# Second expert layer by input halves, an earlier warm-up, and the last row block shared by two engines

**Profile.** How to read it: one execution, slowest core, us unless ns; L and a number is a source line. 1 busy time by engine, 2 the same in 40 slices (tenths; PEclk the granted TensorE clock), 3 DMA queues, 4 the chain that set the end, 5 groups by cost and what they waited for, 6 DMA issues and landing times.

```text
span 374.8 us, 6901 instructions
## 1 busy us (share of the span) xinstructions
PE 332.5 (89%) x1767; PEld 260.6 (70%) x1767; DVE 272.2 (73%) x683; ACT 236.5 (63%) x547; POOL 80.5 (21%) x130
## 2 busy tenths in 40 slices
PE   0970089999999999999999999998599999999996
PEld 0860054468688687786877868843499999999995
DVE  0898877247998889988889898946646666666671
ACT  1585185259787795886968959446355565556553
POOL 3000000001343212032120320221522433433310
PEclk9996579999999999999999999999989999999999
DMA  5999919899999999999999999440001111111111
GB/s 159 368 414 424 413 21 289 308 314 333 403 327 337 414 361 369 402 334 411 371 383 366 369 403 342 161 169 0 0 21 25 30 28 25 25 28 28 24 25 30
DMA packets 32549, 86.69 MB, mean 231 GB/s; under 512 B 14480, under 2 KB 14992, under 8 KB 30864
## 3 DMA queue, kind: packets, MB, share of 16 engines
q1 hardware_dynamic: 31408, 82.77, 60.5%
q0 software_dynamic: 1120, 3.67, 2.8%
HBM read 82.24 MB, written 4.19 MB: 231 GB/s over the span
## 4 chain that ended last, share of the span: by engine, by line
PE 80%; DVE 9%; issue 3%; ACT 3%; POOL 2%; DMA 1%; SPq 1%; POOLq 0%; DVEq 0%; ACTq 0%
PE banks L1127 22%; PE banks L1091 11%; PE banks L1093 11%; PE banks L1092 11%; PE banks L1070 7%; PE banks L1079 6%; PE banks L1138 5%; DMA xm<-x 1%; POOL ga L429 1%; DVE sc L739 1%; PE banks L996 1%; PE banks L1048 1%; PE banks L1114 1%; ACT adj_hi L525 1%; DVE adj_lo L836 1%
## 5 line engine op out<-in xcount | busy, mean ns | idle before, releaser
L836 DVE TENSOR_TENSOR adj_lo<-raw,adj_hi 128x1024 fp32r<-128x1024 f32 x98 | 116.6, 1228 | 30.2 <-ACT adj_hi L525 28.3
L525 ACT ACTIVATE adj_hi<-raw 128x1024 fp32r<-128x1024 f32 x98 | 102.5, 1065 | 40.9 <-DMA raw<-adj_t 28.3
L617 ACT ACTIVATE work<-banks,f_w 128x128 f32<-128x128 f32 x160 | 58.8, 368 | 45.5 <-PE banks L1127 36.3
L1091 PE MATMUL banks<-adj_hi,xt_hi 128*128 128x512 f32 x196 | 80.5, 411 | 0.4 <-DVE adj_lo L836 0.4
L1093 PE MATMUL banks<-adj_hi,xt_lo 128*128 128x512 f32 x196 | 76.5, 390 | 0.0
L1092 PE MATMUL banks<-adj_lo,xt_hi 128*128 128x512 f32 x196 | 76.3, 389 | 0.0
L940 DVE TENSOR_TENSOR f_w<-weff,ws 128x1028 f32<-128x1028 f32 x40 | 49.2, 1235 | 28.4 <-ACT work L617 27.9
L461 POOL COPY f_h<-raw 128x128 f32 x80 | 37.0, 492 | 62.1 <-PE banks L1127 56.4
L1127 PE MATMUL banks<-work,f_w 128*128 128x128 f32 x320 | 46.7, 290 | 0.9 <-ACT work L617 0.5
L1127 PE MATMUL banks<-f_h,f_w 128*128 128x128 f32 x320 | 43.2, 279 | 3.1 <-POOL f_h L461 3.1
L1127 PEld LDWEIGHTS banks<-work,f_w 128*128 128x128 f32 x320 | 39.1, 192 | 8.3 <-ACT work L617 8.3
(11 more groups left out here) (186 smaller groups left out, 351.0 us busy)
## 6 DMA issues: line engine op xcount, KB each, us to landing
raw<-adj_t SPq DMA_DIRECT2D x112, 512.0 KB, 6.4
weff<-wr_t SPq DMA_DIRECT2D x4, 2056.0 KB, 27.2
raw<-adj_t SPq DMA_DIRECT2D x8, 1024.0 KB, 8.2
out_t<-rl SPq DMA_DIRECT2D x80, 32.0 KB, 1.4
xr<-x POOLq DMA_DIRECT2D x8, 256.0 KB, 7.4
xm<-x SPq DMA_DIRECT2D x4, 512.0 KB, 6.8
x2t_dram<-x2t_out POOLq DMA_DIRECT2D x6, 256.0 KB, 6.8
x2t<-x2t_dram SPq DMA_DIRECT2D x1, 1536.0 KB, 6.8
```

Of the source, the lines that this page charges most:

```text
L525: nc.scalar.activation(adj_hi[:, part_of(par, h), :], unit[h % RING], ACT.Copy).then_inc(hi_made, 1)
L617: nc.scalar.activation(dst[:, k * P:(k + 1) * P], bank[first + k][:, 0:P], ACT.Relu, bias=weights[:, at:at + 1]).then_inc(made, 1)
L836: V.tensor_tensor(adj_lo[:, at, :], unit[h % RING], adj_hi[:, at, :].bitcast(F32), ALU.subtract).then_inc(lo_made, 1)
L1091: T.matmul(bank[par][:, :], xt_hi[:, t, :], hi, start=(t == 0), stop=False)
```

**Timings so far.**

| | us, or share |
|---|---|
| median of 3 runs | 378.17 (376.89 to 378.90) |
| profiled execution: its own time | 376.28 |
| its span | 374.8 |
| TensorE busy, share of the span | 332.5 (89%) |
| VectorE busy | 272.2 (73%) |
| ScalarE busy | 236.5 (63%) |
| GpSimd busy | 80.5 (21%) |
| mean granted TensorE clock, share of full speed | 0.966 |
| granted clock from 44 to 52 of the span | 0.50 |

**Task.**

```python
# graph layer on layernorm(x)
h = proj(mobius_matvec(weight, x))            # row factors: norms, artanh, tanh
h = proj(mobius_add(h, proj(expmap0(bias))))
support_t = adj @ logmap0(h)                  # 4096 x 4096 x 128
h = proj(expmap0(support_t))
xt = relu(logmap0(h));  x = x + proj(expmap0(xt))

# expert network on layernorm(x), 64 groups of 64 tokens, one of 16 experts each
h = relu(flat @ Wi.T + bi)                    # 128 -> 256
for l in range(2):
    h = relu(h @ Ws[l].T + bs[l] + routed(h, Wr[l], br[l]) + h)
x = x + h @ Wo.T + bo
```

**Modification.** Four things. TensorE's dummy matmuls, eight instead of nine, wait for `fn_asked` (the last request for logarithms in the row factors) and the wait for `gains_ready` comes after them. The last block's rows are transposed into two banks; ScalarE squares them from one while VectorE takes the ReLU and its squares from the other, and the tanh is asked for before the reciprocal and taken one piece earlier. The last block's layernorm, transposes, copies and `h0` pieces go by halves of 256 tokens on two engines, and the weights of slots 0 and 1 are summed ahead of the pipeline. The second expert layer loops over the halves of its input outside and waits for each one.

```diff
-H0_ON_DVE = (0, 1, 2, 3, 4, 14)
+H0_PARTS = 2 * BLOCKS + 2
+H0_ON_DVE = (0, 1, 2, 3, 4, 14, 16)
...
+        def h0_at(n):
+            if n < KH * (BLOCKS - 1):
+                return n % KH, slice(n // KH * ROWS, (n // KH + 1) * ROWS)
+            j = (n - KH * (BLOCKS - 1)) // KH
+            return n % KH, slice(N - ROWS + j * ROWS // 2, N - ROWS // 2 + j * ROWS // 2)
...
# GpSimd, gather of slot 0
-                        for n in range(KH * BLOCKS - KH, KH * BLOCKS):
+                        for n in range(H0_PARTS - 2, H0_PARTS):
                             h0_waits(pool, n)
...
# ScalarE (h0_half becomes h0_part, with the tokens of h0_at)
             support(BLOCKS - 1, 1)
-            squares(BLOCKS - 1, 1, work[:, 0, :])
-            relu_squares(BLOCKS - 1, work[:, 0, :])
+            act.wait_ge(last_rows, 2)
+            act.wait_ge(norms_asked, BLOCKS - 1)
+            for q in range(TILES):
+                ins = nc.scalar.activation(sq[:, 0, q * D:(q + 1) * D], bank[3][:, q * D:(q + 1) * D], ACT.Square,
+                                           accum_out=ga[:, 0, q:q + 1])
+            ins.then_inc(rows_squared, 1)
             copy_xnt(BLOCKS - 2)
             copy_x2t(BLOCKS - 2, x2t[:, N - 2 * ROWS:N - ROWS])
             for n in range(KH * (BLOCKS - 1)):
-                if n == 8:
+                if n == 7:
                     tanh(BLOCKS - 1)
                 if n not in H0_ON_DVE:
-                    h0_half(n)
-            copy_xnt(BLOCKS - 1)
-            for n in range(KH * (BLOCKS - 1), KH * BLOCKS):
+                    h0_part(n)
+            act.wait_ge(ln_turned, BLOCKS)
+            nc.scalar.activation(xnt[:, N - ROWS:N - ROWS // 2], bank[4][:, 0:ROWS // 2], ACT.Copy).then_inc(xnt_copied, 1)
+            for n in range(KH * (BLOCKS - 1), H0_PARTS):
                 if n not in H0_ON_DVE:
-                    h0_half(n)
+                    h0_part(n)
             copy_x2t(BLOCKS - 1, x2t[:, N - ROWS:N])
...
# VectorE, post step 1
-                    chained(V.tensor_scalar(g[10], g[9], MIN_NORM, None, ALU.max))
-                    V.reciprocal(g[12], g[10]).then_inc(tanh_asked, 1)
+                    V.tensor_scalar(g[10], g[9], MIN_NORM, None, ALU.max).then_inc(tanh_asked, 1)
                     dve.wait_ge(tanh_asked, b + 1)
+                    chained(V.reciprocal(g[12], g[10]))
...
# VectorE after the blocks
             normalise(BLOCKS - 2, 0)
-            dve.wait_ge(native_used, BLOCKS)
-            for n in range(2):
-                h0_half(n)
+            dve.wait_ge(last_rows, 1)
+            V.tensor_scalar(work[:, 0, :], bank[1], 0.0, None, ALU.max).then_inc(relu_made, 1)
+            dve.wait_ge(relu_made, BLOCKS)
+            for q in range(TILES):
+                rows = work[:, 0, q * D:(q + 1) * D]
+                ins = V.scalar_tensor_tensor(out=rl[:, q * D:(q + 1) * D], in0=rows, scalar=1.0, in1=rows,
+                                             op0=ALU.mult, op1=ALU.mult, accum_out=ga[:, 1, q:q + 1])
+            ins.then_inc(relu_squared, 1)
             post(BLOCKS - 1, 1, 0)
-            for n in range(2, 5):
-                h0_half(n)
+            for n in range(5):
+                h0_part(n)
             post(BLOCKS - 1, 1, 1, work[:, 0, :])
...
             post(BLOCKS - 1, 1, 2, work[:, 0, :])
             post(BLOCKS - 1, 1, 3, work[:, 0, :])
...
-            normalise(BLOCKS - 1, 1)
-            h0_half(KH * (BLOCKS - 1))
+            dve.wait_ge(half_used, (BLOCKS - 1) * HALVES)
+            expert_weights(first_values[0][0], 0)
+            dve.wait_ge(rstd_ready, BLOCKS)
+            for q in range(TILES):
+                V.tensor_scalar(ln_out[:, q * D:(q + 1) * D], xr[:, 1, q, :], mv_b[:, q, 0:1], rstd_b[:, q, :],
+                                ALU.subtract, ALU.mult).then_inc(last_ln, 1)
+            dve.wait_ge(last_turned, 1)
+            V.tensor_copy(xnt[:, N - ROWS // 2:N], bank[1][:, 0:ROWS // 2]).then_inc(last_xnt, 1)
+            h0_part(14)
+            h0_part(16)
+            dve.wait_ge(gathered, 2)
+            expert_weights(first_values[1][0], 1)
...
# TensorE
+            pe.wait_ge(fn_asked, 3)
+            keep_warm(8)
             pe.wait_ge(gains_ready, 1)
-            keep_warm(9)
             blocks(pe, block_step, peeled=4)
-            rows_of_block(BLOCKS - 1, 1)
+            pe.wait_ge(support_copied, BLOCKS)
+            for to in (1, 3):
+                for q in range(TILES):
+                    mm = T.transpose(bank[to][:, q * P:(q + 1) * P], work[:, 1, q * P:(q + 1) * P], ident[:, :])
+                mm.then_inc(last_rows, 1)
             turn_ln(BLOCKS - 2)
             turn_x2(BLOCKS - 2, 0)
...
-            turn_ln(BLOCKS - 1)
+            pe.wait_ge(x2_ready, BLOCKS * TILES)
             turn_x2(BLOCKS - 1, 1)
-            h0_sums(BLOCKS - 1)
+            for to, q0, turned in ((4, 0, ln_turned), (1, 2, last_turned)):
+                pe.wait_ge(last_ln, q0 + 2)
+                if to == 4:
+                    pe.wait_ge(xnt_copied, BLOCKS - 1)
+                for q in range(2):
+                    mm = T.transpose(bank[to][:, q * P:(q + 1) * P], ln_out[:, (q0 + q) * P:(q0 + q + 1) * P], ident[:, :])
+                mm.then_inc(turned, 1)
+            pe.wait_ge(xnt_copied, BLOCKS)
+            h0_sums(KH * (BLOCKS - 1))
+            h0_sums(KH * (BLOCKS - 1) + 1)
+            pe.wait_ge(last_xnt, 1)
+            h0_sums(KH * (BLOCKS - 1) + 2)
+            h0_sums(KH * (BLOCKS - 1) + 3)
...
+            def second_layer(s, w, h):
+                for k in range(KH):
+                    pe.wait_ge(h1_made, KH * s + k + 1)
+                    for m in range(KH):
+                        mm = T.matmul(bank[L1_BANK + m][:, 0:P], weights(w, 1, k, m), h[:, k * P:(k + 1) * P],
+                                      start=(k == 0), stop=(k == KH - 1))
+                        if k == KH - 1:
+                            mm.then_inc(l1_done, 1)
...
                 if live(s):
-                    pe.wait_ge(h1_made, KH * s + KH)
-                    routed(f_w[q], 1, f_h1[q % 2], L1_BANK, l1_done)
+                    second_layer(s, f_w[q], f_h1[q % 2])
```

More of the change, by code:

```diff
@@ L255, in build @@
         h0_on_act = sem("h0_on_act")
+        last_rows = sem("last_rows")
+        last_ln = sem("last_ln")
+        last_turned = sem("last_turned")
+        last_xnt = sem("last_xnt")
         h0_on_dve = sem("h0_on_dve")
@@ L589, in _, with h0_part @@
             blocks(act, block_step, peeled=4)
-            def h0_half(n):
+            def h0_part(n):
                 act.wait_ge(wi_done, n + 1)
-                b, k = n // KH, n % KH
-                nc.scalar.activation(h0[:, k, b * ROWS:(b + 1) * ROWS], bank[H0_BANKS[n % 4]], ACT.Relu,
-                                     bias=bi_sb[:, k:k + 1]).then_inc(h0_on_act, 1)
+                k, tokens = h0_at(n)
+                sums = bank[H0_BANKS[n % 4]][:, 0:tokens.stop - tokens.start]
+                nc.scalar.activation(h0[:, k, tokens], sums, ACT.Relu, bias=bi_sb[:, k:k + 1]).then_inc(h0_on_act, 1)
             support(BLOCKS - 1, 1)
-            squares(BLOCKS - 1, 1, work[:, 0, :])
-            relu_squares(BLOCKS - 1, work[:, 0, :])
+            act.wait_ge(last_rows, 2)
[4 more added lines that the diff above has]
+            ins.then_inc(rows_squared, 1)
             copy_xnt(BLOCKS - 2)
@@ L931, in _, with h0_part @@
             blocks(dve, block_step)
-            def h0_half(n):
+            def h0_part(n):
                 dve.wait_ge(wi_done, n + 1)
-                b, k = n // KH, n % KH
-                V.tensor_scalar(h0[:, k, b * ROWS:(b + 1) * ROWS], bank[H0_BANKS[n % 4]], bi_sb[:, k:k + 1], 0.0,
-                                ALU.add, ALU.max).then_inc(h0_on_dve, 1)
+                k, tokens = h0_at(n)
+                sums = bank[H0_BANKS[n % 4]][:, 0:tokens.stop - tokens.start]
+                V.tensor_scalar(h0[:, k, tokens], sums, bi_sb[:, k:k + 1], 0.0, ALU.add, ALU.max).then_inc(h0_on_dve, 1)
             def expert_weights(e, q):
@@ L942, in expert_weights, with sum_of_slot @@
                                 ws[:, :, :], ALU.add).then_inc(w_summed, 1)
+            def sum_of_slot(s, values):
+                e = nc.s_assert_within(values[0], 0, EXPERTS, skip_runtime_bounds_check_because=BOUNDED)
+                expert_weights(e, s)
             normalise(BLOCKS - 2, 0)
-            dve.wait_ge(native_used, BLOCKS)
-            for n in range(2):
-                h0_half(n)
+            dve.wait_ge(last_rows, 1)
[6 more added lines that the diff above has]
+            ins.then_inc(relu_squared, 1)
             post(BLOCKS - 1, 1, 0)
-            for n in range(2, 5):
-                h0_half(n)
+            for n in range(5):
+                h0_part(n)
             post(BLOCKS - 1, 1, 1, work[:, 0, :])
-            post(BLOCKS - 1, 1, 2, work[:, 0, :])
-            post(BLOCKS - 1, 1, 3, work[:, 0, :])
```

(46 more changed lines are left out.)

**After the run.** New time over old: 0.953, so faster.

The changed kernel takes 360.19 us (median of 4 runs, 359.43 to 361.44), the kernel before 377.93 in the same comparison. The ratio is 0.953, 95% interval 0.949 to 0.958: 17.7 us less, where 9.4 were forecast and 364.5 was the lower end of the range. The profiled execution took 359.43, its span is 357.9 (374.8 before), and the mean granted clock of TensorE is 0.976.

A forecast was written before the change was run, and what follows sets the result against it. The prediction took TensorE to bound the kernel where the change acts; 2.5 us at the start, 2.9 at the hand-over and 4 in the slots sum to 9.4 us, giving 368.8 us, range 364.5 to 373.5.

The forecast's parts named there:

- the expert slots: The 40 expert slots: half of a 0.2 us shorter period, 0.1 times 40, 4 us off.
- the loop: In each slot, four ScalarE ReLUs (1.71) then 0.80 until the second layer's first half is summed: 2.51 falls to 2.31 us.
- the idle time ahead of the sum: In the slots, up to 1.05 us of VectorE before a weight sum; with 1.23 and 0.47 it makes up to 2.75.
- The start: Before the first row block: dummy passes moved into VectorE's shadow free 3.2 us, 2.5 net.
- its deduction: In the first block: about 0.7 us goes back if a short stretch still runs at half clock.
- The hand-over: From the last block to the experts: 1.2 for the tanh, 1.2 for half blocks, 0.5 for gathers, sum 2.9 us.
- The shorter wait for the tanh: In the hand-over: VectorE's wait of 1.64 us falls by about 1.2, as ScalarE takes the tanh one ReLU earlier.
- The work by half blocks: In the hand-over: a copy and a ReLU run on two engines, about 1.2 us less.
- The gathers: In the hand-over: GpSimd's first two gathers have no VectorE weight sums beside them, an estimated 0.5 us less.

**Why the prediction was wrong.**

The direction was right and so was the bound, TensorE's chain. The size was not: 17.7 us came where 9.4 were forecast, and nearly all of the miss is one term, the expert slots.

**The main cause of the gain, and the step that failed.** The forecast took 4 us for the 40 expert slots. They gave 11.8 of the span's 16.9, of which 39 periods shorter by 0.275 are 10.7. That is the main cause: TensorE starts the second layer on the first half of its input and ends the two outputs close together, and so no longer waits for ScalarE. With the second layer by halves alone the kernel took 366.85 us beside 378.55, and its slots went from a period of 2.51 us to 2.23. TensorE then runs 20 passes of 0.112 back to back, and the wait for ScalarE ahead of the second layer, 0.20 in the row of its weight load, is gone. The forecast had found the loop (ReLUs, second layer, ReLUs) and its shrinking to 2.31, but then halved the gain, because VectorE's weight sum, outputs and the idle time ahead of the sum added up to as much as 2.75. That idle time was taken for a cost of VectorE, since the engine named as its releaser had long been done. It wasn't one: over the slots it fell from 0.81 us on average to 0.60 with the change, and to 0.44 when half of the output layer was left out and the period fell to 2.06. There was no cap to share the gain with. The 1.05 us of idle time in the forecast's sum was also the longest of its kind, not the mean. VectorE's own work in a slot can't be over 2.06: its sum and outputs are 1.70, and the sum keeps its distance of about 1.5 us from the end of TensorE's output layer at the periods of 2.51, 2.23 and 2.06 alike, so the idle time moves with TensorE. What fills that distance stays open. Halving cost the forecast 4 us of the 7.8 by which it missed the slots.

**The loop itself was also mis-sized, by 0.08 a slot.** It was put at 2.31 and the period came to 2.23. The four ReLUs were taken at 1.71. That was the spacing of the matmul outputs that they read, 0.45 apart; a ReLU alone takes 0.37. In the new order two outputs end 0.22 apart and the four take 1.48, so ScalarE's loop falls to 2.06 (the period when half of the output layer was left out), under TensorE's 2.23. This is 2.7 us over the slots. The two ingredients were told apart: waiting for both halves in the new order gave 2.51 again (370.26 us), starting early in the old order gave 2.29, both together give 2.23. So the early start is worth 0.22 a slot and the order 0.055, and the order alone nothing.

**The start was right but for its deduction.** 3.2 us were to be freed by the earlier warm-up, and 0.7 of them given back to a half clock in block 0. 3.1 came, and in the profile none went back: the dummy passes ran at 0.50, the granted clock was 0.92 in the two microseconds from 48 of the span and 1.00 from there. The early warm-up alone gave 2.95 of the span up to block 0, and the eight blocks took 194.8 us against 194.6.

**The hand-over came out 0.9 short, and as near as that only by luck.** 2.9 us were forecast, 2.0 came, and a loss and a larger gain that were not forecast offset each other. The shorter wait for the tanh was put at 1.2 and gave 0.1: VectorE now makes its five ReLUs, 4.18 us, between the norms and the row factors, so the tanh's input is asked for later, and the shorter wait behind it (1.08 for 1.64) only makes up for that. The early weight sum stood in the way of GpSimd's power, which took 1.98 beside it and 1.01 before; up to the normalisation the hand-over was 0.65 later than before, with the tanh's 0.1 counted in. GpSimd's work ended 0.87 after VectorE's sum did, as though it had only begun behind it. The Trainium skill, "SBUF — State Buffer", section "SBUF: two separate sides", says that VectorE (with two inputs in SBUF, among other cases) and GpSimd share a port pair as an exclusive lock, so that the later one waits for the whole instruction; this trace agrees. The work by half blocks, from the normalisation to GpSimd's first gather of tokens, gave 1.15 (1.2 forecast). The gathers, with the first weights already summed, gave 1.5 (0.5 forecast): 0.63 us from the first gather to the first slot instead of 2.17.

**A gain that was not in the sum.** The kernel before loses the clock at its first slots: TensorE is idle for 3.1 us ahead of them, and 2.1 us after they begin the clock falls to 0.50 for about three microseconds. With the shorter hand-over the gap is 1.36 us and the clock stays at 1.00. The shared last block and the early weight sums alone gave 1.1 us in the slots in this way, at an unchanged period. With the second layer by halves alone the clock fell too, and its slots were only 0.33 us longer than the change's, so on top of the second layer the clock was worth at most about 0.3.

**What to carry to other kernels.**

Idle time in front of an instruction is a cost only if it stays when the rest gets faster; when the named releaser was long done, compare its length at several periods, and look for an earlier event from which the instruction keeps the same distance, before counting it against the engine. Busy time of a group of dependent pieces (1.71 for four ReLUs of 0.37) can be the producer's spacing: compare it with the mean of one from the costliest groups. In a loop between two engines with two-part data, let the consumer begin on the first part and order its work so that all its results end close together; check with the early start alone and with the order alone which of them pays.

**What the runs showed of the hardware.**

Whether the clock fell at the first slots went with the gap ahead of them; no run changed the gap alone. In the three profiled kernels with 3.1 us of idle TensorE (before, the second layer alone, the warm-up alone) the granted clock fell to 0.50, at moments between about 0.5 us before the first slot's start and 2.1 after it, and stayed there for about three microseconds; in the five with 1.36 or 1.37 us (the change, its shared last block alone, and the three variants of its slots) it stayed at 1.00. At the start, a gap of 0.66 us behind 3.64 us of dummy passes left the clock at 1.00 in the changed kernel.

A GpSimd power of 128 x 4 took 1.01 us alone and 1.98 when VectorE's 1.23 us sum of two tensors had started 0.12 before it.
